# Six-tile spans that open their own banks, and row sums from ScalarE's copy, in a two-layer graph kernel

### What is the reference?

```python
h = relu(layernorm(x))
logit = relu(concat(h[src], h[dst]) @ W_kind + b_kind) @ W_a + b_a
ex  = exp(logit - segment_max(logit, dst)[dst])
den = segment_sum(ex, dst)                       # sum of ex over a node's edges
z   = segment_sum(ex / den[dst] * h[src], dst)
x   = x + relu(concat(h, z) @ W_node + b_node)
h   = relu(layernorm(x))
w_in, w_out = segment_sum(w, dst), segment_sum(w, src)
c   = w * rsqrt(w_out[src] * w_in[dst])
agg = segment_sum(h[src] * rsqrt(deg_out)[src] * c, dst) * rsqrt(deg_in)
x   = x + relu(agg @ W_1 + b_1)
```

### Which lines change?

A span takes HEAD = 5 tiles in one piece and then extra + 1 tiles one by one (6 tiles at least, before 8 at least). The first product of a span opens the bank (start=True) instead of ScalarE's clearing and a closing product. ScalarE's copy of a span leaves the sum of each of its rows (accum_out). One product of these sums with fold_m for each matrix gives its sums by span and node; two small transfers through DRAM lay them out by node. The products with ones, and the waits on them, go.

```diff
@@ add_span (TensorE)
-                pe.wait_ge(bank_clear, n + 1)
+                if n >= 2:
+                    pe.wait_ge(span_out, n - 1)
                 pe.wait_ge(span_ready, n + 1)
+                for j in range(HEAD - 1):
+                    product(pick_dst[slot][:, j:j + 1, :, :], first + j, j == 0)      # start on the first
                 with pe.Fori(0, extra + 1) as i:
-                    for j in range(GROUP):
-                        pe.matmul(out_bank[rows3, :], pick_dst[slot][:, bass.ds(at_pick + j, 1), :, :],
-                                  pick_src[:, bass.ds(q + j, 1), :], start=False, stop=True, skip_group_check=True)
-                pe.matmul(out_bank[rows3, 0:B], zeros[:, rows3], node_no[:, 0:B], start=False, stop=True,
-                          skip_group_check=True).then_inc(span_full, 1)
+                    product(pick_dst[slot][:, bass.ds(tile_no(pe, i + (HEAD - 1)), 1), :, :], first + (HEAD - 1) + i)
+                product(pick_dst[slot][:, bass.ds(tile_no(pe, extra + HEAD), 1), :, :], first + extra + HEAD).then_inc(span_full, 1)
@@ fold_span (TensorE)
+                if sp == SPANS - 1:
+                    r = n // SPANS
+                    if r == 0:
+                        pe.wait_ge(arg_ready, 1)
+                    pe.matmul(bank[7][0:SPANS, 4 * P - (r + 1) * SPAN:4 * P - r * SPAN], by_row[:, r, :], fold_m[:, :],
+                              start=True, stop=True).then_inc(rows_summed, 1)
@@ keep_span, keep_rows (ScalarE)
-                act.activation(span_sum[n % 2][0:3 * SPAN, :], bank[4 + n % 2][0:3 * SPAN, :], ACT.Copy).then_inc(span_out, 1)
-                if n + 2 < 2 * SPANS:
-                    act.wait_ge(span_out, n + 1)
-                    clear_bank(n + 2)
+                act.activation(span_sum[n % 2][0:3 * SPAN, :], bank[4 + n % 2][0:3 * SPAN, :], ACT.Copy,
+                               accum_out=by_row[:, n // SPANS, n % SPANS:n % SPANS + 1]).then_inc(span_out, 1)
+            def keep_rows(r):                 # after adjwT (r = 0), after adjT_hi (r = 1)
+                act.wait_ge(rows_summed, r + 1)
+                act.activation(by_span[:, r, :], bank[7][0:SPANS, 4 * P - (r + 1) * SPAN:4 * P - r * SPAN], ACT.Copy).then_inc(rows_kept, 1)
...
-            act.wait_ge(den_done, 1)          # ahead of layer 2's adjT_hi
@@ GpSimd
+            for r, (tgt, landed) in enumerate(((wsum, wsum_in), (den, den_in))):
+                pool.wait_ge(rows_kept, r + 1)
+                pool.dma_start(sum_row[r], by_span[:, r, :]).then_inc(rows_out[r], 16)
+                pool.wait_ge(rows_out[r], 16)
+                pool.dma_start(tgt[:, :], sum_row[r].rearrange("s j -> (s j)")[0:N].rearrange("(b p) -> p b", p=P),
+                               allow_slow_non_contiguous=True).then_inc(landed, 16)
@@ spread (VectorE)
+                head = pick_dst[slot][:, 0:HEAD, :, :]
+                at_head = bass.ds(eng_first(dve, first), HEAD)
+                dve.tensor_tensor(head[:, :, 2, :], ..., ALU.is_equal).then_inc(head_made, 1)
                 with dve.Fori(0, extra + 1) as i:
-                    dve.tensor_tensor(pick_dst[slot][:, bass.ds(at_pick, GROUP), 2, :], ..., ALU.is_equal)
-                step(dve.memset(span_end[:, 2 * n:2 * n + 1], 0.0))
+                    dve.tensor_tensor(pick_dst[slot][:, bass.ds(at_pick, 1), 2, :], ..., ALU.is_equal)
+                dve.memset(span_end[:, 2 * n:2 * n + 1], 0.0).then_inc(tail_made, 1)
+                dve.wait_ge(head_made, n + 1)
+                dve.tensor_tensor(head, ..., ALU.mult)
+                dve.wait_ge(tail_made, n + 1)
                 with dve.Fori(0, extra + 1) as i:
-                    dve.tensor_tensor(picks, ..., ALU.mult)        # GROUP tiles
+                    dve.tensor_tensor(pick_dst[slot][:, bass.ds(at_pick, 1), :, :], ..., ALU.mult)
@@ in_sums, exp_sums, after layer 2's adjT_lo (VectorE)
-                dve.wait_ge(wsum_kept, 1)
+                dve.wait_ge(wsum_in, 16)
...
-                dve.wait_ge(den_done, 1)
-                dve.tensor_scalar(den[:, :], bank[7][:, 0:4 * B:4], TINY, None, ALU.max).then_inc(den_kept, 1)
+                dve.wait_ge(den_in, 16)
+                dve.tensor_scalar(den[:, :], den[:, :], TINY, None, ALU.max).then_inc(den_kept, 1)
...
-            dve.wait_ge(wsum_done, 1)
-            dve.tensor_copy(wsum[:, :], bank[0][:, 0:B]).then_inc(wsum_kept, 1)
             second_h(0)
@@ features and the main sequence (TensorE)
-                        if i == 0 and not first_layer and f == 0:
-                            pe.wait_ge(wsum_kept, 1)
+                        if i == 0 and first_layer and f == K - 1:
+                            pe.wait_ge(rows_kept, 2)
...
-            for m in range(B):
-                for s in range(B):
-                    for a in range(2):
-                        ins = pe.matmul(bank[7][:, 4 * m:4 * m + 4], adjT[a][:, s, m * P:(m + 1) * P], ones_r[:, :],
-                                        start=(s == 0 and a == 0), stop=(s == B - 1 and a == 1))
-            ins.then_inc(den_done, 1)
-            products(C_BOT + K, range(BLOCK_H, B), keep=True)
-            pe.wait_ge(x2_step, 1)
-            for m in range(B):
-                for s in range(B):
-                    ins = pe.matmul(bank[0][:, m:m + 1], adjwT[:, s, m * P:(m + 1) * P], ones_f[:, 0:1],
-                                    start=(s == 0), stop=(s == B - 1))
-            ins.then_inc(wsum_done, 1)
+            products(C_BOT + K, range(BLOCK_H, B))
```

More of the change, by code:

```diff
@@ L18 @@
 SPAN = 40
-GROUP = 8
+HEAD = 5
 TILE_HH, TILE_OO = 2, 12
@@ L172, in build @@
         span_row, _ = sb("span_row", [1, 6, 2 * WORDS], F32, over=lift_at + T * 4)
-        above, _ = sb("above", [1, SPANS, 7], F32, over=lift_at + 3 * T * 4 - 128)
         in_reach = [sb(f"in_reach{r}", [1, SPANS, T], F16, over=rows_at + REPS * CE * 4 + r * SPANS * T * 2)[0] for r in range(2)]
@@ L184, in build @@
         ones_f, _ = sb("ones_f", [P, 1], F32)
-        ones_r, _ = sb("ones_r", [P, 4], F32R)
         nhalf, _ = sb("nhalf", [P, B], F32)
@@ L195, in build @@
         wsum, _ = sb("wsum", [P, B], F32)
+        by_row, _ = sb("by_row", [3 * SPAN, 2, SPANS], F32)
+        by_span, _ = sb("by_span", [SPANS, 2, SPAN], F32, over=lift_at + 1024)
         sums, _ = sb("sums", [P, B, 4], F32)
@@ L209, in build @@
         h_row = nc.dram_tensor("h_row", [N, D], F32, kind="Internal").ap()
+        sum_row = [nc.dram_tensor(f"sum_row{r}", [SPANS, SPAN], F32, kind="Internal").ap() for r in range(2)]
         lift_row = nc.dram_tensor("lift_row", [NC, CT, P], F32, kind="Internal").ap()
@@ L222, in build @@
         consts = sem("consts"); own = sem("dve_step"); consts2 = sem("pool_consts_own")
-        idsf_ready = sem("idsf_ready"); ones_ready = sem("ones_ready"); ids_kept = sem("ids_kept"); idsT_ready = sem("idsT_ready"); ids_ready = sem("ids_ready")
+        idsf_ready = sem("idsf_ready"); ids_kept = sem("ids_kept"); idsT_ready = sem("idsT_ready"); ids_ready = sem("ids_ready")
         var_ready = sem("var_ready"); rstd_ready = sem("rstd_ready")
@@ L228, in build @@
         lift_ready = sem("lift_ready"); lift_out = sem("lift_out"); last_out = sem("last_out"); lift_in = sem("lift_in"); max_done = sem("max_done")
-        span_ready = sem("span_ready"); span_full = sem("span_full"); span_out = sem("span_out"); bank_clear = sem("bank_clear"); folded = sem("folded"); deg_done = sem("deg_done"); src_made = sem("src_made"); own_act = sem("act_step");
-        sums_out = sem("sums_out"); wsum_done = sem("wsum_done"); wsum_kept = sem("wsum_kept"); den_done = sem("den_done"); den_kept = sem("den_kept"); rden_ready = sem("rden_ready"); fdst_ready = sem("fdst_ready"); adjwT_ready = sem("adjwT_ready")
+        head_made = sem("head_made"); tail_made = sem("tail_made"); span_ready = sem("span_ready"); span_full = sem("span_full"); span_out = sem("span_out"); folded = sem("folded"); deg_done = sem("deg_done"); src_made = sem("src_made"); own_act = sem("act_step");
+        sums_out = sem("sums_out"); rows_summed = sem("rows_summed"); rows_kept = sem("rows_kept"); rows_out = [sem(f"rows_out{r}") for r in range(2)]; wsum_in = sem("wsum_in"); den_in = sem("den_in"); den_kept = sem("den_kept"); rden_ready = sem("rden_ready"); fdst_ready = sem("fdst_ready"); adjwT_ready = sem("adjwT_ready")
         wsum_ready = sem("wsum_ready"); wdeg_ready = sem("wdeg_ready"); fac_ready = sem("fac_ready")
@@ L308, in tile_at, with span_code, eng_first, tile_no @@
             return next(i0 + q - t0 for i0, t0, n in RUNS if t0 <= q < t0 + n)
-        def span_code(eng, words, sp):
-            code = (words[sp // 2] >> (9 * (sp % 2))) & 511
+        def span_code(eng, words, n):
+            sp = n % SPANS
+            code = (words[n // SPANS * WORDS + sp // 2] >> (12 * (sp % 2))) & 4095
             return eng.snap(code & 63), eng.snap(code >> 6)
-        def group_at(eng, first, i):
```

(99 more changed lines are left out.)

### What does the profiler show before the change?

The page is one execution under the profiler, slowest core; times in us unless marked ns, Lnnn a source line. Parts: engine busy times, 40 slices in busy tenths (PEclk is TensorE's granted clock), DMA queues, the critical chain, the costliest instruction groups (busy, mean ns, idle before and its releaser), DMA issues.

```text
span 643.3 us, 7799 instructions
## 1 busy us (share of the span) xinstructions
PE 570.6 (89%) x2561; PEld 369.9 (57%) x2561; DVE 418.8 (65%) x692; ACT 226.6 (35%) x281; POOL 159.2 (25%) x153
## 2 busy tenths in 40 slices
PE   3979999999999798971699959989999999679997
PEld 2768887444444343421344447756668888558885
DVE  6966467277797997785959686455653763386235
ACT  4412444995725521001010842235541622015110
POOL 3200000687653746541755000000000000021000
PEclk9989999999999989997799958799999989769999
DMA  8974832899999999997899910400007253003002
GB/s 333 391 268 157 294 99 102 302 412 409 411 415 411 381 404 415 409 411 318 293 412 409 388 59 11 166 1 2 2 1 262 100 195 99 0 1 130 1 33 98
DMA packets 43653, 144.81 MB, mean 225 GB/s; under 512 B 5408, under 2 KB 5728, under 8 KB 43616
## 3 DMA queue, kind: packets, MB, share of 16 engines
q1 hardware_dynamic: 22000, 69.22, 29.1%
q0 software_dynamic: 18432, 67.12, 26.4%
q10 hardware_dynamic: 3184, 7.99, 3.3%
HBM read 131.70 MB, written 12.62 MB: 224 GB/s over the span
## 4 chain that ended last, share of the span: by engine, by line
PE 43%; DVE 24%; DMA 16%; POOL 7%; issue 6%; DVEq 2%; ACT 2%; ACTq 1%; POOLq 0%
PE banks L1073 18%; DMA rows<-table,ids_i 11%; PE banks L1224 7%; PE banks L1165 7%; POOL rows L429 6%; DVE masked L787 6%; PE banks L1241 6%; DVE rows L765 5%; DVE rows L766 4%; PE banks L1179 3%; DMA lift<-lift_row 2%; DMA lift_row<-liftT 2%; DVE stats L664 1%; PE banks L1189 1%; DVE stage L799 1%
## 5 line engine op out<-in xcount | busy, mean ns | idle before, releaser
L429 POOL DMA_INDIRECT rows<-table,ids_i x124 | 139.1, 1122 | 182.6 <-DMA table<-stage 82.7
L1093 PE MATMUL banks<-w_raw,fT_raw 128*128 128x512 f32 x384 | 168.5, 599 | 10.5 <-DMA w_raw<-in_L_gnn_W_hn_dram 4.0
L1093 PEld LDWEIGHTS banks<-w_raw,fT_raw 128*128 128x128 f32 x384 | 73.0, 191 | 105.4 <-issue 92.3
L765 DVE TENSOR_TENSOR rows<-rows 128x1024 f32<-128x1024 f32 x62 | 75.7, 1221 | 48.0 <-DMA rows<-table,ids_i 47.7
L674 DVE TENSOR_TENSOR w_lo<-w_raw,w_hi 128x1024 fp32r<-128x1024 f32 x40 | 48.4, 1223 | 57.5 <-ACT w_hi L472 52.4
L1073 PE MATMUL banks<-w_hi,fT_hi 128*128 128x512 f32 x200 | 79.6, 398 | 4.5 <-DVE w_lo L674 3.5
L1073 PE MATMUL banks<-w_lo,fT_hi 128*128 128x512 f32 x200 | 79.1, 396 | 0.0
L1073 PE MATMUL banks<-w_hi,fT_lo 128*128 128x512 f32 x200 | 78.8, 394 | 0.0
L766 DVE SCALAR_TENSOR_TENSOR rows<-rows,wa_rep 128x1024 f32<-128x1024 f32 x62 | 76.0, 1225 | 2.1
L1136 PE MATMUL banks<-w_raw,fT_raw 128*128 128x512 f32 x128 | 56.9, 606 | 18.9 <-DVE xf L819 18.9
L472 ACT ACTIVATE w_hi<-w_raw 128x1024 fp32r<-128x1024 f32 x40 | 41.7, 1059 | 88.7 <-PE banks L1073 73.9
(11 more groups left out here) (167 smaller groups left out, 648.8 us busy)
## 6 DMA issues: line engine op xcount, KB each, us to landing
w_raw<-in_L_gnn_W_ho_dram SPq DMA_DIRECT2D x16, 512.0 KB, 7.8
table<-stage SPq DMA_DIRECT2D x32, 256.0 KB, 7.8
w_raw<-in_L_gnn_W_oo_dram SPq DMA_DIRECT2D x16, 512.0 KB, 6.9
w_raw<-in_L_gnn_W_on_dram SPq DMA_DIRECT2D x16, 512.0 KB, 6.1
w_raw<-in_L_gnn_W_hn_dram SPq DMA_DIRECT2D x16, 512.0 KB, 6.7
w_raw<-in_L_gnn_W_hh_dram SPq DMA_DIRECT2D x16, 512.0 KB, 7.4
w_raw<-in_L_gnn_W_dram SPq DMA_DIRECT2D x8, 512.0 KB, 3.4
lift<-lift_row ACTq DMA_DIRECT2D x7, 512.0 KB, 8.0
```

Of the source, the lines that this page charges most:

```text
L429: pool.indirect_dma_start(out=rows[:, slot, side, :], out_offset=None, in_=table[kind][side], in_offset=bass.IndirectOffsetOnAxis(ap=ids_i ...
L765: step(dve.tensor_tensor(rows[:, r, 0, :], rows[:, r, 0, :], rows[:, r, 1, :], ALU.add))
L1093: ins = pe.matmul(bank[j][:, :], fT_raw[:, k, m * P:(m + 1) * P], w_raw[:, c % SLOTS, n * H:(n + 1) * H], start=(k == 0), stop=(k == K - 1))
```

### What were the times without the change?

| | |
|---|---|
| median of 3 runs | 644.88 us (642.95 to 651.94) |
| profiled execution, own time | 645.16 us |
| its span in the profile | 643.3 us |
| TensorE busy | 570.6 us (89%) |
| VectorE busy | 418.8 us (65%) |
| ScalarE busy | 226.6 us (35%) |
| GpSimd busy | 159.2 us (25%) |
| mean granted TensorE clock | 0.938 |

### What was expected?

TensorE was taken to limit the spans from about 421 us, and VectorE's serial work on x to gate it later. Later stretch 19.5 us, spans 5 us: 644.9 - 19.5 - 5 = 620.4 us; predicted 620.5, between 613 and 629.

### What happened to the run time?

New time over old: 0.9539, so faster.

| | before | changed |
|---|---|---|
| median | 643.91 us (4 runs, 642.19 to 651.94) | 612.44 us (4 runs, 611.59 to 618.33) |
| ratio | | 0.9539, 95% interval 0.9461 to 0.9618 |
| profiled execution, own time | 645.16 us | 611.59 us |
| its span | 643.3 us | 609.6 us |
| TensorE busy / products | 570.6 us / 2561 | 541.2 us / 2425 |

What follows compares the result with a forecast made beforehand.

Steps and rivals of the forecast that it cites:

- VectorE's wait for the weight sums: After the attention layer's products: without the 15.21 us wait, VectorE starts block 1 earlier and the last gate comes some 15 us earlier.
- Denominator products: On TensorE's path in the attention layer: removing the 32 small products saves their own time, 3.47 us.
- About 1 us for less idling ahead of layer 2's features: First 78 products behind the gate took 265 ns each; less idling there should give back about 1 us.
- Spans: 26 spans: VectorE's own round, already 2.93 us, limits the gain to 0.25 us on some 20 spans, 5 us.
- Six products for eight take off about 0.5 us: In each span: two products fewer take about 0.5 us off TensorE's 3.0 us.
- The other side: In the spans: single-tile loops make VectorE's round about 3.6 us, losing 16 us, 641 us total; within 2% given 0.06.

### Why was the prediction right on the side and short on the size?

A gain of 24.5 us was forecast, from 644.9 to 620.4 us; 31.5 us came, from 643.9 to 612.4, just below the stated range of 613 to 629 us. The side and the main cause were right; the terms for the denominator products and for the spans were too small. Put back one at a time, the weight-sum products with their wait, the denominator products and the old form of spans cost 16.7, 8.6 and 10.0 us, 35.3 together and so 3.8 more than the whole; 3.1 us of the middle one lie, in its profiled execution, in a front that nothing had changed.

**Main cause: VectorE's wait for the weight sums.** The prediction said that VectorE idles 15.21 us until TensorE's 32 weight-sum products end, and that without them the serial work on the blocks of x, and with it the last gate, the start of the last 75 products of layer 2's features on TensorE, comes 15 us earlier. So it was: that idle time is zero after the change, and with products and wait put back the kernel took 629.1 us instead of 612.4, with 15.00 us of idle time in front of block 1 of x again and the gate 15.15 us later. With the products put back but nobody waiting it took 617.5 us: the wait alone is worth 11.6 us. What counted most was not the 3.7 us of work but its place: VectorE takes its work in order, and a wait for a number that it needed only much later stood ahead of three blocks that were ready or nearly so.

**Denominator products: the right term, mis-sized.** The prediction took off 3.47 us, their own time. Put back alone, they cost 3.47 us and 1.8 us more, since the 72 products behind them took 18.10 us instead of 16.33 at a lower granted clock (0.78 to 0.79 over 8 us). In the kernel before, the clock behind them was 0.62 from 519 to 523 us, and it was there to be read. From layer 1's features to the last gate the parts add up: 3.5 of products, 1.7 of clock, 15.2 of idle time, 20.4 of the 20.6 us measured.

**About 1 us for less idling ahead of layer 2's features: not shown.** The last 75 products of these features took 17.32 us instead of 19.24. But in the kernels that put something back or added something elsewhere they took 17.3 us twice, at a granted clock of 1.00, and 18.7 to 18.9 us three times, with 0.57 to 0.68 in one window of 4 us; two of these three have no edit near them. How much of the 1.9 us belongs to the change, and how much is where the clock happened to fall, stays open.

**Spans: the step that failed.** A span is the set of edge tiles whose products TensorE sums in one bank. The prediction held that VectorE's own round of a span was 2.93 us and would cap the gain at 0.25 us a span, 5 us in all. The 2.93 us were the distance between two starts on the chain of waits, and they held a wait of 0.65 us for TensorE; a round without one took 2.19 us before and 1.98 after. In the kernel before, the chain of waits runs through TensorE from 420.9 us to the end of the spans, and TensorE's round fell from 2.95 to 2.13 us, where VectorE's free round would have allowed 1.98. With the old form of spans put back the kernel took 622.4 us: the spans gave 10.0 us.

**"Six products for eight take off about 0.5 us": right for a span (0.44 us), and not what the spans gained.** With eight tiles in the new form the kernel took 614.8 us: 7.6 us below the old form, and only 2.4 above six tiles, within the spread. In the profiled executions the stretch from the maxima to the features took 82.3 us in the old form, 71.9 with eight tiles in the new form and 73.4 with six. So the gain there is the new form's. In that form a product starts every 218 ns at best (1.31 us for six), in the old loop every 240 to 300 ns (1.92 to 2.40 us for eight), and the closing product, 0.07 us, is gone, with a fold of 0.82 instead of 0.93 us. The Trainium skill, "TensorE: Matmul & The Clock Gate", section "Wait — 56ns, not 53.3ns?", puts back-to-back products of 512 columns at 215.7 ns at the full clock; the new form's 218 ns agree within 1.1%, the old one stayed above it. The old form ran 416 fused register instructions on TensorE's sequencer for 208 products, the new one with eight tiles 234 for as many, which fits, but no run took the registers away alone: what part of the 20 to 80 ns a product is theirs was only argued.

**What was given back.** At 2.13 us a span instead of 2.95 the 22 spans from the maxima on could have gained some 18 us; the trace shows 9.0. Two places hold the rest. Three spans ran at the half clock, 11.7 us instead of 6.4, which no kernel with eight tiles showed. And ahead of the second span with a seventh tile TensorE waited 1.96 us for VectorE, and then its seven products took 3.23 us, at a granted clock of 0.57 over 4 us, where those of the first such span took 1.53: 3.7 us together. That wait, of 1.8 to 2.0 us, stands in all five profiled kernels with six tiles, the low clock behind it only in some. With the 1.3 us gap ahead of the three slow spans filled by six products, the kernel took 616.1 us, no gain; in its profiled execution the low clock lay elsewhere, so what brings it is not settled.

**The other side** (single-tile loops stretch VectorE's round to 3.6 us, 641 us in all) came for two of the 26 rounds only. Where a span has a seventh tile each loop runs twice, and the round took 3.2 and 3.57 us; elsewhere it runs once, and a free round got shorter, 1.98 us, for all its added instructions.

2.2 us of the profile's 33.7 lie ahead of the node maxima. A kernel with the old form of spans got there as early (396.28 us) as the changed one (396.11), and one that differs from the changed one only behind the spans at 399.18: that is spread, not an effect of the spans.

### What carries over to other kernels?

Look for the longest idle time in front of an engine that works in order, and ask who needs the number that it waits for: taking a wait away from the head of a serial chain was the largest single part of the gain here, 11.6 of 31.5 us. Before taking the distance between two starts as an engine's own round, read the bracket of the second start: if it names another engine, the round is shorter. And a loop whose count depends on the data has a second price where it runs twice: look for those rounds by themselves. Price small products in the middle of a dense stretch with what the granted clock does behind them, not by their own time alone.

### What did the runs show of the hardware?

- TensorE without a pause does not by itself keep the clock. Through 32 products of 4 columns in 3.47 us, and in the dense products behind them, it was busy all the time, and the granted clock read 0.79 and 0.78 in two windows of 4 us; behind 32 products of one column it read 0.50 for 4 us. The two levels are 1.2 and 2.4 GHz. The Trainium skill, "TensorE: Matmul & The Clock Gate", section "What's actually happening", has it that "the default state is throttled, and activity releases the throttle"; the traces agree that dense products bring the clock back (1.00 in the 4 us after the window at 0.78).
- The same code met the half clock at different places in different kernels that were alike up to there: at 415 to 426 us in some, up to 415 or 418 us in others. Such a stretch costs about 5 us here, as much as many a change. Likewise 75 products of the same kind took 17.3 us in three kernels at a granted clock of 1.00, and 18.7 to 18.9 us in three others, with a window of 4 us at 0.57 to 0.68.
- ScalarE's row sum with a copy of 120 x 512 costs a second instruction of 194 ns; the copy itself stays at 595 ns (598 before).
- An operation of VectorE on addresses from registers, placed behind its own wait, started 0.60 to 0.68 us after the end of the instruction that released it; in the new form the multiplication behind the wait has its addresses ready beforehand, and no such gap stands in the free rounds; that this is why two more instructions a round left it shorter was not tried by itself.
